# A graph layer with top-1 experts on one core: how the first two batches are loaded and aggregated

**Profile.** The page is one execution under the profiler, slowest core; times in us unless marked ns, Lnnn a source line. Parts: engine busy times, 40 slices in busy tenths (PEclk is TensorE's granted clock), DMA queues, the critical chain, the costliest instruction groups (busy, mean ns, idle before and its releaser), DMA issues.

```text
span 451.3 us, 7016 instructions
## 1 busy us (share of the span) xinstructions
PE 402.1 (89%) x1890; PEld 334.5 (74%) x1890; DVE 359.1 (80%) x821; ACT 241.5 (54%) x488; POOL 139.2 (31%) x166
## 2 busy tenths in 40 slices
PE   7879999999999999999999999999999995575620
PEld 6658888888888888888888888888888885464520
DVE  4887977786968787878778787878784689999992
ACT  4534363645454545454545454545452527999992
POOL 3453404040404040404040403031200008999940
PEclk9989999999999999999999999999999999969785
DMA  7743625343433435252525252525202778899998
GB/s 225 241 163 124 273 97 184 105 175 116 163 137 142 155 123 179 100 186 93 186 93 186 93 186 93 186 93 186 93 6 93 282 259 292 283 389 408 408 407 339
DMA packets 28315, 85.07 MB, mean 189 GB/s; under 512 B 2064, under 2 KB 2064, under 8 KB 24592
## 3 DMA queue, kind: packets, MB, share of 16 engines
q1 hardware_dynamic: 23952, 68.18, 42.0%
q0 software_dynamic: 4352, 16.78, 10.7%
HBM read 68.18 MB, written 16.78 MB: 188 GB/s over the span
## 4 chain that ended last, share of the span: by engine, by line
PE 77%; DVE 10%; issue 4%; POOL 3%; DMA 2%; ACT 1%; DVEq 1%; POOLq 0%; SPq 0%
PE bank L743 25%; PE bank L745 25%; PE bank L744 25%; DVE arena L699 4%; POOL arena L317 3%; DVE arena L712 2%; DVE xlo L497 1%; PE bank L853 1%; DMA arena<-x_dram 1%; DVE alo L497 1%; DMA arena<-adj_t_dram 1%; PE bank L750 0%; DVE arena L642 0%; ACT router_w_rows L468 0%; DVEq L699 0%
## 5 line engine op out<-in xcount | busy, mean ns | idle before, releaser
L743 PE MATMUL bank<-ahi,xhi 128*128 128x512 f32 x256 | 102.4, 400 | 5.5 <-DVE alo L497 3.3
L745 PE MATMUL bank<-ahi,xlo 128*128 128x512 f32 x256 | 100.6, 393 | 0.0
L744 PE MATMUL bank<-alo,xhi 128*128 128x512 f32 x256 | 100.3, 392 | 0.0
L743 PE MATMUL bank<-thi,whi 128*128 128x512 f32 x240 | 93.4, 389 | 0.0
L745 PE MATMUL bank<-thi,wlo 128*128 128x512 f32 x240 | 93.4, 389 | 0.0
L744 PE MATMUL bank<-tlo,whi 128*128 128x512 f32 x240 | 93.4, 389 | 0.0
L267 POOL DMA_DIRECT2D arena<-w_dram x16 | 12.4, 776 | 245.1 <-issue 245.1
L384 ACT ACTIVATE thi<-bank 128x512 fp32r<-128x512 f32 x64 | 38.0, 597 | 76.0 <-PE bank L745 75.4
L374 ACT ACTIVATE whi<-arena 128x512 fp32r<-128x512 f32 x60 | 32.9, 620 | 68.6 <-DMA arena<-w_dram 68.6
L529 DVE TENSOR_TENSOR tlo<-bank,thi 128x512 fp32r<-128x512 f32 x64 | 43.8, 687 | 32.0 <-ACT thi L384 32.0
L497 DVE TENSOR_TENSOR xlo<-arena,xhi 128x512 fp32r<-128x512 f32 x64 | 43.8, 740 | 24.3 <-ACT xhi L352 19.3
(11 more groups left out here) (90 smaller groups left out, 539.3 us busy)
## 6 DMA issues: line engine op xcount, KB each, us to landing
arena<-x_dram SPq DMA_DIRECT2D x30, 1024.0 KB, 5.5
arena<-w_dram POOLq DMA_DIRECT2D x16, 1024.0 KB, 5.8
arena<-adj_t_dram SPq DMA_DIRECT2D x14, 1024.0 KB, 4.8
out_dram<-arena SPq DMA_DIRECT2D x13, 1024.0 KB, 11.1
out_dram<-arena SPq DMA_DIRECT2D x12, 256.0 KB, 4.9
arena<-x_dram SPq DMA_DIRECT2D x8, 256.0 KB, 5.5
arena<-adj_t_dram SPq DMA_DIRECT2D x8, 256.0 KB, 5.7
router_w_rows<-router_wt_dram SPq DMA_DIRECT2D x1, 1024.0 KB, 7.2
```

The lines of the kernel that those rows point to most:

```text
L743: nc.tensor.matmul(dst, shi, mhi, start=start, stop=False)
L744: nc.tensor.matmul(dst, shi, mlo, start=False, stop=False)
L745: return nc.tensor.matmul(dst, slo, mhi, start=False, stop=stop)
```

**Timings so far.**

| | before |
|---|---|
| median of 3 runs | 453.48 us (453.33 to 453.81) |
| the profiled execution, its own time | 453.12 us |
| its span in the trace | 451.3 us |
| mean granted TensorE clock | 0.965 |
| PE busy | 402.1 us (89%) |
| DVE busy | 359.1 us (80%) |
| ACT busy | 241.5 us (54%) |
| POOL busy | 139.2 us (31%) |
| HBM read, written | 68.18 MB, 16.78 MB |
| weights of a batch, 1024 KB, issue to landing | 5.8 us (median of 16) |

**Computes.**

```python
scores = x.mean(axis=1) @ router_w + router_b
top1 = jnp.argmax(scores, axis=-1)
W = expert_w[top1]
support = jnp.einsum('bnh,bhk->bnk', x, W)
out = jnp.einsum('bnm,bmk->bnk', adj, support)
# mean and var: of out, over all rows of the batches with the same expert
y = relu((out - mean[top1]) * rsqrt(var[top1] + 1e-5) * bn_gamma[top1] + bn_beta[top1])
result = layernorm(x + y)          # over the last axis, without scale and shift
```

**Patch.** Batch 0 is loaded in halves (two chunks each of x and adj) in place of quarters; batches 1 and 2 are loaded whole. Batch 1 gets staging slots of its own, so that its loads wait for nothing. The router's weights and bias are one table, and gamma and beta another, which is loaded after batch 2. Batch 2's loads wait for batch 0's splits and sum in place of the first weights. Batch 0 is aggregated into `o_bank`, batch 1 into `t_bank`; batch 1 goes chunk by chunk over three banks, and then over the fourth. GpSimd no longer subtracts for batch 1's adj, VectorE does all four chunks; GpSimd sums batch 1's x into a buffer of its own ahead of the first load of weights.

```diff
-            load_chunks(0)
-            sp.dma_start(rw[:, :, :].rearrange("p e h -> p (e h)"), router_wt.partition_broadcast(P)).then_inc(loaded_const, 16)
-            sp.dma_start(rb[:, :], router_b.partition_broadcast(P)).then_inc(loaded_const, 16)
-            sp.dma_start(gb[:, 0], gamma).then_inc(loaded_const, 16)
-            sp.dma_start(gb[:, 1], beta).then_inc(loaded_const, 16)
-            load_chunks(1)
-
-            sp.wait_ge(loaded_w, 16)
-            sp.wait_ge(alo1_done, C - 1)
-            with sp.Fori(2, B) as i:
+            for t in range(2):
+
+                two = slice(t * 2 * H, (t + 1) * 2 * H)
+                sp.dma_start(slot(x_stage, 2 * t, 2), x_by4[0, :, two]).then_inc(loaded_x0[t], 16)
+                sp.dma_start(slot(a_stage, 2 * t, 2), adj_by4[0, :, two]).then_inc(loaded_a0[t], 16)
+            sp.dma_start(slot(x_stage1), x_by4[1]).then_inc(loaded_x1, 16)
+            sp.dma_start(router_rows[:, :], router.partition_broadcast(P)).then_inc(loaded_router, 16)
+            sp.dma_start(slot(a_stage1), adj_by4[1]).then_inc(loaded_a1, 16)
+
+            sp.wait_ge(xlo_done, C)
+            sp.wait_ge(xsum_done, 1)
+            sp.dma_start(slot(x_stage), x_by4[2]).then_inc(loaded_x, 16)
+            sp.wait_ge(alo_done, C)
+            sp.dma_start(slot(a_stage), adj_by4[2]).then_inc(loaded_a, 16)
+            sp.dma_start(gb[:, :, :, :].rearrange("p s e c -> p (s e c)"), gamma_beta).then_inc(loaded_bn, 16)
+            with sp.Fori(3, B) as i:
                 load_xa(i)
...
-            sum_x(0, chunks=True)
-
-            for c in range(C - 1):
-                pool.wait_ge(ahi_done, C + c + 1)
-                nc.gpsimd.tensor_tensor(alo[:, c, :], slot(a_stage, c), ahi[:, c, :].bitcast(F32),
-                                        ALU.subtract).then_inc(alo1_done, 1)
+            sum_x(0, first=True)
+            sum_x(1, xsum1, x_stage1, first=True)
             load_w(0, first=True)
-            sum_x(1, chunks=True)
...
             for c in range(C):
-                chunk_hi(0, c, xhi0, ahi0)
+                chunk_hi(xhi0, x_stage, c, loaded_x0[c // 2], xhi_done)
+                chunk_hi(ahi0, a_stage, c, loaded_a0[c // 2], ahi_done)
             for c in range(C):
-                if c == C // 2:
-                    t_hi(0, 0, first=True)
-                chunk_hi(1, c, xhi, ahi)
-            t_hi(0, 1, first=True)
-            t_hi(0, 2, first=True)
-            t_hi(0, 3, first=True)
+                chunk_hi(xhi, x_stage1, c, loaded_x1, xhi_done)
+            for c in range(C):
+                chunk_hi(ahi, a_stage1, c, loaded_a1, ahi_done)
+            for c in range(C):
+                t_hi(0, c, first=True)
...
             for c in range(C):
-                chunk_lo(0, c, (xhi0, xlo0), (ahi0, alo0))
+                x_chunk_lo(0, c, xlo0, xhi0, x_stage)
+                a_chunk_lo(0, c, alo0, ahi0, a_stage)
+            for c in range(C):
+                x_chunk_lo(1, c, xlo, xhi, x_stage1)
             route(0, first=True)
             for c in range(C):
-                if c == C // 2:
-                    t_lo(0, 0)
-                    pick(0, first=True, bank=o_bank[0])
-                chunk_lo(1, c, (xhi, xlo), (ahi, alo))
-            t_lo(0, 1)
-            t_lo(0, 2)
-            t_lo(0, 3)
-            route(1)
+                a_chunk_lo(1, c, alo, ahi, a_stage1)
+            pick(0, first=True)
+            for c in range(C):
+                t_lo(0, c, first=True)
+            route(1, total=xsum1)
             w_lo(0, range(1))
             pick(1, bank=o_bank[1])
...
             def aggregate_1():
 
-                for h in range(C):
-                    pe.wait_ge(tlo_done, h + 1)
-                    for m in range(C):
-                        if h == C - 1 and m == C // 2:
-                            score(1, o_bank[1])
-                        if h == 0 and m < C - 1:
-                            pe.wait_ge(xlo_done, C + m + 1)
-                            pe.wait_ge(alo1_done, m + 1)
-                        elif h == 0:
-                            pe.wait_ge(alo_done, C + 1)
-                        cols = slice(h * P, (h + 1) * P)
-                        mm = product(t_bank[h][:, :], ((xhi[:, m, cols], xlo[:, m, cols]), (ahi[:, m, :], alo[:, m, :])),
-                                     m == 0, m == C - 1)
-                    mm.then_inc(t_full, 1)
+                def part(m, h):
+                    cols = slice(h * P, (h + 1) * P)
+                    mm = product(t_bank[h][:, :], ((xhi[:, m, cols], xlo[:, m, cols]), (ahi[:, m, :], alo[:, m, :])),
+                                 m == 0, m == C - 1)
+                    if m == C - 1:
+                        mm.then_inc(t_full, 1)
+
+                for m in range(C):
+                    pe.wait_ge(alo_done, C + m + 1)
+                    for h in range(C - 1):
+                        if m == 0 and h == 1:
+                            score(0, scores_ps)
+                        part(m, h)
+                pe.wait_ge(scores_read, 1)
+                for m in range(C):
+                    if m == C // 2:
+
+                        pe.wait_ge(tlo_done, C)
+                        score(1, o_bank[1])
+                    part(m, C - 1)
```

More of the change, by code:

```diff
@@ L24, with build @@
 AX_X = mybir.AxisListType.X
-def build(nc, x, adj_t, w, router_wt, router_b, gamma, beta, out):
+def build(nc, x, adj_t, w, router, gamma_beta, out):
     B, N, H = x.shape
@@ L77, in build @@
         x_stage, a_stage, w_stage, w_stage_last = OUT0 + B - 2, OUT0 + B - 1, 5, 3
-        rw = sb("router_w_rows", [P, E, H])
-        rb = sb("router_b_rows", [P, E])
+        x_stage1, a_stage1 = OUT0 + B - 4, OUT0 + B - 3
+        router_rows = sb("router_rows", [P, E * H + E])
+        rw = router_rows[:, 0:E * H].rearrange("p (e h) -> p e h", e=E)
+        rb = router_rows[:, E * H:]
         gb = sb("gamma_beta", [P, 2, E, C])
         xsum = sb("xsum", [P, H])
+        xsum1 = slot(OUT0 + B - 5, 0)
         junk = sb("junk", [P, H])
@@ L123, in build @@
         scores_ps = t_bank[C - 1]
[L125 to L128, removed]
+        loaded_router, loaded_bn = sem("loaded_router"), sem("loaded_bn")
+        loaded_x0 = [sem(f"loaded_x0_half{t}") for t in range(2)]
+        loaded_a0 = [sem(f"loaded_a0_half{t}") for t in range(2)]
+        loaded_x1, loaded_a1 = sem("loaded_x1"), sem("loaded_a1")
         loaded_x, loaded_a = sem("loaded_x"), sem("loaded_a")
@@ L171, in _ @@
         def _(sp):
[L172 to L181, removed]
             def load_xa(i):
@@ L268, in load_w, with sum_x @@
                                w_v[bass.ds(e, 1)].rearrange("e p c k -> (e p) c k")).then_inc(loaded_w_last if last else loaded_w, 16)
[L270 to L274, removed]
+            def sum_x(i, dst=xsum[:, :], stage=x_stage, first=False):
+                if first:
+                    pool.wait_ge(loaded_x1 if i else loaded_x0[0], 16)
                 else:
                     pool.wait_ge(loaded_x, 16 * (i - 1))
-                if not (chunks and i == 0):
                     pool.wait_ge(racc_done, E * i)
-                nc.gpsimd.tensor_tensor(xsum[:, :], slot(x_stage, 0), slot(x_stage, 1), ALU.add).then_inc(xsum_step, 1)
+                nc.gpsimd.tensor_tensor(dst, slot(stage, 0), slot(stage, 1), ALU.add).then_inc(xsum_step, 1)
+                if first and not i:
+                    pool.wait_ge(loaded_x0[1], 16)
                 for c in range(2, C):
-                    if chunks:
-                        pool.wait_ge(loaded_xc[c], 16 * (i + 1))
                     pool.wait_ge(xsum_step, (C - 2) * i + c - 1)
-                    nc.gpsimd.tensor_tensor(xsum[:, :], xsum[:, :], slot(x_stage, c),
-                                            ALU.add).then_inc(xsum_done if c == C - 1 else xsum_step, 1)
-            sum_x(0, chunks=True)
-            for c in range(C - 1):
-                pool.wait_ge(ahi_done, C + c + 1)
-                nc.gpsimd.tensor_tensor(alo[:, c, :], slot(a_stage, c), ahi[:, c, :].bitcast(F32),
-                                        ALU.subtract).then_inc(alo1_done, 1)
+                    nc.gpsimd.tensor_tensor(dst, dst, slot(stage, c), ALU.add).then_inc(xsum_done if c == C - 1 else xsum_step, 1)
+            sum_x(0, first=True)
+            sum_x(1, xsum1, x_stage1, first=True)
             load_w(0, first=True)
-            sum_x(1, chunks=True)
             with pool.Fori(1, B - 1) as i:
@@ L358, in a_hi, with chunk_hi @@
                     nc.scalar.activation(ahi[:, c, :], slot(a_stage, c), ACT.Copy).then_inc(ahi_done, 1)
[L360 to L364, removed]
+            def chunk_hi(part, stage, c, loaded, done):
+                act.wait_ge(loaded, 16)
+                nc.scalar.activation(part[:, c, :], slot(stage, c), ACT.Copy).then_inc(done, 1)
             def w_hi(i, first=False, last=False):
@@ L383, in t_hi @@
                     act.wait_ge(o_full, C * i)
```

(35 more changed lines are left out.)

**Effect.** The kernel needs nearly the same time, 0.14% less.

The changed kernel takes 452.69 us (median of 20 runs, 451.42 to 453.32) against 453.33 us before (20 runs). The ratio is 0.9986, with a 95% interval of 0.998 to 0.9993. So the gain is real but small: 0.14%, or 0.64 us by the medians, where 4.4 us was forecast. The time lies above the forecast range.

The account below looks back on a forecast made before the run. The prediction took TensorE to bound the kernel until about 385 us of 451. The first projection moving from 37.6 to 33 us gave 4.6 us less, taken as 4.4: 449.1 us, range 446.6 to 452.0.

Parts of the forecast that it names:

- the first projection starts at 33 us: Start-up: weights with split and second routing may hold the projection until about 33 us, against 37.6 us before, 4.6 us less.
- TensorE bounds the kernel; what the start-up gives reaches the end nearly whole: Whole kernel: TensorE bounds until about 385 of 451 us, so the start-up gain reaches the end nearly whole; stores only shift.
- Batch 0's products start at 9.2 us and end at 20.1 us: Batch 0's aggregation: products start about 9.2 us, 1.5 us later than before, and run without a gap to 20.1 us.
- I expect no slow clock: Batch 0's and 1's products: no gaps, so no slow clock, with batch 1's products ending at 32.1 us.
- 5.2 MB land at 19.6 us: Start-up loads: batches 0 and 1 and the router table, starting near 3 us at about 316 GB/s, land at 19.6 us.
- Batch 1's first product follows at 20.9 us, and there are no more gaps: Batch 1's aggregation: first product at 20.9 us; each chunk feeds 2.0 us of matmuls against 0.7 us for a conversion.
- The weights are asked for near 25 us, and the projection may be held until about 33 us: Before the first projection: weights asked for near 25 us, 5.8 us on their way, may hold it until about 33 us.
- The way to the other side: the second adjacency lands at 24 us, and the clock is lost again: Batch 1: late adjacency, clock costs 2 us, products end at 38.4 us, kernel 454.3 us; slower by over 0.2% had 0.07.

**Why the prediction was wrong.**

The main cause: the change keeps VectorE busy without slack from 8 to 31 us, and GpSimd's sums of x stretch VectorE's 128x512 subtractions from 0.69 to 1.77 us just then. So VectorE reached batch 1's adjacency at 22.84 us, 5.5 us after ScalarE had begun to convert it. With the sums cut to 8 of 512 columns, all else kept, VectorE reached it at 18.40 us and the kernel took 449.93 us, which is inside the forecast range: a ratio of 0.992 to the kernel before, where the change alone gives 0.9986. That is 3.0 us (0.0066 of 453.3 us; 2.5 us by the medians) of the 3.8 us missing from the forecast gain; the first projection came 2.1 us earlier.

Step by step, of the forecast that the first projection starts at 33 us (it started at 36.34 us, and at 37.66 us before):

- *TensorE bounds the kernel; what the start-up gives reaches the end nearly whole.* TensorE does bound the middle, to about 371 us (from 374 us on it waits for up to 2.0 us at a time). The first projection came 1.32 us earlier and the last statistics on a bank still 1.31 us earlier, but the medians differ by 0.64 us. From the last statistics to the end the trace took 83.2 us before and 84.1 us after. What slips there stays open. One stretch looks like it: from 15 to 20 us behind the moment when the affine coefficients are ready the DMA moved 309 GB/s before and 236 GB/s after. But the stretches beside it give most of that back: over the first 30 us behind that moment the kernel after moved 0.10 MB less, 0.3 us at 408 GB/s. Nor is the slip a fixed share of the gain: with narrow sums and a longer warm-up the first projection came 5.55 us earlier than before, and the time was 5.0 us less; with the weights requested early the first projection came 2.42 us earlier and the time was 2.50 us less (2.1 us by the ratio). From the first projection to the end it was 413.6 us before, and 414.0 to 414.8 us in the changed kernel and the six variants of it that were run.
- *Batch 0's products start at 9.2 us and end at 20.1 us.* The forecast's own terms add up to 9.5 us (8.17, 0.63 and 0.69), not 9.2. They started at 8.66 us, as the first half of the adjacency was there sooner, converted from 7.25 us. But TensorE had been idle for 2.81 us by then, and the granted clock was 0.50 from 9 to 12 us. The last matmul started at 21.02 us, so they ended 1.2 us later than forecast. Before, the idle time was 1.38 us and the clock stayed at 1.00. "I expect no slow clock" was wrong. Undoing that alone gained nothing: six more rounds of warm-up kept the clock up at the first products, but the wait for VectorE ahead of batch 1 grew to 2.77 us, the clock fell behind it, and the kernel took 453.19 us (ratio 1.0008). With the sums cut as well, the same warm-up took the time from 449.93 to 448.09 us.
- *5.2 MB land at 19.6 us.* They did better: the stage moved 377 GB/s at a share of 0.96, where 316 GB/s was taken for a full one, and batch 1's adjacency was being converted at 17.34 us.
- *Batch 1's first product follows at 20.9 us, and there are no more gaps.* **This is the step that failed.** It added a conversion of 0.63 us and a subtraction of 0.69 us to the landing, as if VectorE stood ready. VectorE's queue held batch 0's splits (five of the eight at 1.77 us each, to 17.6 us), four splits of batch 1's x and four routing products first, and it reached the adjacency at 22.84 us. The first product came at 23.57 us, 2.7 us late. The adjacency chunks themselves then came fast enough, as forecast.
- *The weights are asked for near 25 us, and the projection may be held until about 33 us.* They were requested at 27.81 us, since the first choice waits in the same queue, behind the adjacency. Before, the request went out at 23.97 us. The split of the weights' first chunk then took 1.79 us beside another sum, ahead of the second choice. So the projection was held 1.25 us beyond the end of batch 1's products. With the weights requested early for a fixed expert the hold was gone and the kernel took 451.11 us (ratio 0.9953).
- *The way to the other side: the second adjacency lands at 24 us, and the clock is lost again.* ScalarE converted it from 17.34 us. That this risk hung on the number of loads ahead of it in the queue was not seen. With batch 0 in quarters and the rest of the change kept, the queue issued batch 1's x 2.9 us later, TensorE paused for 5.53 us, and the kernel took 454.47 us (ratio 1.0021), slower than before.

The times in the forecast and in the run add up: 1.15 us more on batch 0, 1.5 us more of pause (2.3 against 0.8 us), 0.3 us more on batch 1 and 0.35 us more of hold make the 3.3 us between 33 and 36.34 us.

That GpSimd's work slows VectorE could be read before the run: the kernel before has it too. These are rows of its timelines, first GpSimd's sums of batches 0 and 1, and then VectorE beside them:

```profile
9.25 3.55 POOL L284 TENSOR_TENSOR xsum<-xsum,arena 128x512 f32<-128x512 f32 x2 [0.46 <-DMA arena<-x_dram]
...
24.93 1.26 POOL L279 TENSOR_TENSOR xsum<-arena 128x512 f32<-128x512 f32 x1
26.34 2.97 POOL L284 TENSOR_TENSOR xsum<-xsum,arena 128x512 f32<-128x512 f32 x2
```

```profile
9.87 1.77 DVE L497 TENSOR_TENSOR xlo<-arena,xhi 128x512 fp32r<-128x512 f32 x1
11.57 1.78 DVE L497 TENSOR_TENSOR alo<-arena,ahi 128x512 fp32r<-128x512 f32 x1
13.28 0.68 DVE L497 TENSOR_TENSOR xlo<-arena,xhi 128x512 fp32r<-128x512 f32 x1
...
24.35 2.40 DVE L497 TENSOR_TENSOR alo<-arena,ahi 128x512 fp32r<-128x512 f32 x1
26.68 1.87 DVE L529 TENSOR_TENSOR tlo<-bank,thi 128x512 fp32r<-128x512 f32 x3
```

Beside the sums of batch 0 two subtractions of tensors in SBUF took 1.77 and 1.78 us, and the next, behind the sums, 0.68 us. One beside the sums of batch 1 took 2.40 us. Three with one operand in PSUM took 0.62 us each beside those same sums. The Trainium skill, page "SBUF — State Buffer", section "Who interferes with whom", has the rule: a VectorE instruction with two SBUF inputs contends with a GpSimd instruction that reads SBUF, and one with at most one SBUF input, outside the 2-port modes, doesn't. The traces agree, with 2.40 against 0.62 us here and 1.77 against 0.69 us in the changed kernel with full and with narrow sums.

**What to carry to other kernels.**

When a change removes waits for data, add up the next engine's queue in program order, each instruction at its duration beside what runs then, before calling the data's landing the start of the next stage. A mean duration hides this: here the same subtraction took 0.69 or 1.77 us, and the spread was in the timeline. A pause of TensorE should be priced with the clock behind it, and a repair of the clock may be worth nothing while another engine holds the same stretch: here the longer warm-up gained nothing with the full sums, and 1.84 us with the narrow ones.

**What the runs showed of the hardware.**

- What the clock did behind a pause of TensorE differed. Ahead of the first products, idle times of 2.81 us (the changed kernel) and 3.21 us (narrow sums) left it at 0.50 at once, for about 3 and 6 us. Behind 2.92 us (the second sum moved behind the request for the weights) and 2.51 us (weights requested early) it was full at first and fell about 0.8 us later. Behind 2.77 us ahead of batch 1, with the longer warm-up, it fell about 0.9 us after the matmuls resumed. Behind one of 1.79 us, ahead of the last products of batch 1 with the second sum moved, it was at half speed for 3.4 us, and behind 1.96 us in the kernel before it was 0.57 from 27 to 31 us. Behind 2.16 us in the changed kernel, and behind 1.38 us ahead of the first products before, it stayed at 1.00. The length of the idle time alone doesn't sort these.
- Eight issues of 256 KB in place of four of 512 KB put the next load's issue at 5.83 us in place of 2.88 us. The eight issues took 0.38 to 1.34 us each, and batch 1's adjacency was converted 3.3 us later. An issue that seems cheap beside its transfer delayed everything queued behind it.
- From 7.7 to 21 us the DMA rate rose from 278 GB/s (share 0.88) to 377 GB/s (share 0.96) with the change. With batch 0 back in quarters it was 390 GB/s (share 1.00), so the halves aren't what raised it. What that kernel kept is batch 1 loaded whole into slots of its own.
